# Picking the pixels of the first 128 tokens with one-hot products instead of indirect transfers, in a four-layer vision tower

## The chip, the cores and the metric

The kernel runs on one core of one Trainium2 chip. The metric is the device time of one launch in microseconds (us). PE is TensorE, PEld its weight loads, DVE VectorE, ACT ScalarE, POOL GpSimd and SP SyncE; the last of them only issues DMAs here.

## The reference, cut to what matters

The input is two images of 3 x 64 x 64 values. A tokenizer looks at them at three patch sizes (1, 2 and 4 pixels), takes the patches in the order of a Hilbert curve, given as index arrays, groups 16 of them to a token, and projects each group to 64 features. The three levels are interpolated to 256 tokens per image, put side by side and projected to 192 features:

```python
def _level(x, idx, W, b, p, gp):
    t = x.reshape(Bsz, C, h, p, h, p).transpose(0, 2, 4, 3, 5, 1).reshape(Bsz, h * h, p * p * C)
    t = t[:, idx]
    t = t.reshape(Bsz, h * h // gp, gp * p * p * C)
    return t @ W.T + b
```

At patch size 1 there are 4096 pixels per image, so 256 tokens of 16 pixels with 3 channels. Behind the tokenizer come four layers of attention and feed-forward parts, some with experts, on the 2 x 256 tokens. They are as in the reference before and after the change.

## The kernel before, in words

The program is written out by hand for each engine: the function `tower` calls the same steps on five objects, one per engine, and each object issues only its own engine's instructions, so each engine's order is the order of the steps in `tower`. Engines meet at semaphores, named in `SEMS`. A wait stops everything queued behind it on its engine.

The start of the program is `begin`, `bias_table`, `decay`, `tokens`, and then the first `settle` (a layer norm, with products in front of it that only keep TensorE at work, `run_warm`).

- `begin`: ACT issues five loads of small tables (`first`, `cols`, `rows`, `consts`, `spread`; the line of the first four is L1168, that of the last L1169), all counted on one semaphore, `small_loaded`. SP issues the load of the indices (L1902). DVE clears some tiles (L1352 to L1360).
- `bias_table`: all that follows on PE and DVE waits for `small_loaded`. PE makes one product for a table of position biases (`rel` by `buckets`, 12x512), DVE copies it to `reltab` (L1393), and SP stores that (L1908). SP's loads of weights (L1922, L1931) stand behind this store in SP's queue.
- `decay`: a chain of small DVE instructions (L1656 to L1673) with three ACT functions between them (L1219, L1221, L1223) for a later layer.
- `tokens`: POOL waits for the indices and issues 42 indirect DMAs (L1792), each of which fetches one row for each of 128 partitions: 8 for patch size 2 (`p1`), 2 for patch size 4 (`p2`), 16 for the pixels of tokens 0 to 127 (`pixels_gathered0`) and 16 for those of tokens 128 to 255 (`pixels_gathered1`). Only behind them POOL begins to split the first weights into two parts (L1831, L1833), which the first layer's products need. DVE reorders the patches (L1366), PE turns them (L684, L689), multiplies them by the weights of levels 1 and 2, interpolates, and adds up these two levels for all four tiles of 128 tokens. Then comes a loop over the two halves of each image's tokens: DVE reorders the pixels of the half (L1374), PE turns them (L719) and multiplies them twice, and DVE adds the bias and writes `h` (L1379). DVE's reorder of the second half stands behind its additions of the first.

In the profile the tiles of this part appear under the names of the buffers that they are cut from: `prob` holds the fetched and the reordered patches and pixels, `probT`, `spare` and `ctx` what is made of them, `vext` the table `first`. All of PE's products have one line, L673, because a helper issues them; a 32-bit product appears in the profile as two instructions. `run_warm` is the product bank<-consts of 128x384.

## Time and profile before

| | us |
|---|---|
| median of 3 runs | 1240.25 |
| lowest and highest run | 1232.76, 1241.15 |
| the profiled execution, its own time | 1236.58 |
| its span in the profile | 1234.6 |
| PE busy | 1112.1 (90%) |
| DVE busy | 516.5 (42%) |
| POOL busy | 482.6 (39%) |
| ACT busy | 431.4 (35%) |

The profile is of one execution. Its span leaves out 2 us before and behind the recorded part. A busy time is the sum over the whole span; in the first 60 us the shares are quite different from these, and that stretch is read by the timeline.

### The profile page before, as it was taken

To read this page: it belongs to the slowest core of one execution; us is meant where nothing else is said; L and a number is where in the kernel's file an instruction comes from. 1 tells how busy PE (TensorE), PEld (TensorE's weight loads), DVE (VectorE), ACT (ScalarE), POOL (GpSimd) and SP (SyncE) were. 2 spreads that over 40 slices of the span, in tenths; PEclk is the share of its full clock that TensorE was granted. 3 is DMA by queue.
4 is the path that set the end of the run, shared out by engine and by line. 5 is a ranking of instruction groups with operands and counts; after the bars stand their busy time and mean duration, and the time that the engine had idled before them with its cause. 6 is when DMAs were issued, how large, how long until landed. Compare 5 with 4: busy or idle time off the path is not lost. (4 is left out here: it accounts for less than half of the span.)

```text
span 1234.6 us, 17802 instructions
## 1 busy us (share of the span) xinstructions
PE 1112.1 (90%) x6656; PEld 913.4 (74%) x6656; DVE 516.5 (42%) x1716; ACT 431.4 (35%) x1090; POOL 482.6 (39%) x521
## 2 busy tenths in 40 slices
PE   3499898889899899999989989999897899888898
PEld 2267786676776789987677678998566798666787
DVE  2042636666446321124644542012655443466331
ACT  1032316548258232216725723221402211156321
POOL 6720605465455333335545543331312324244330
PEclk9998999999999999999999999999858999999999
DMA  6000430020100112332020012223000014200210
GB/s 247 3 26 30 150 125 27 2 96 2 61 30 2 63 72 90 146 110 71 2 90 1 2 52 84 90 94 100 38 2 20 20 40 137 90 1 6 85 45 14
DMA packets 21215, 72.94 MB, mean 59 GB/s; under 512 B 3166, under 2 KB 8798, under 8 KB 20874
## 3 DMA queue, kind: packets, MB, share of 16 engines
q1 hardware_dynamic: 19208, 67.32, 15.5%
q10 hardware_dynamic: 578, 4.20, 0.8%
q8 instruction: 53, 0.87, 0.3%
q0 software_dynamic: 1344, 0.30, 0.3%
q14 instruction: 32, 0.26, 0.1%
HBM read 71.38 MB, written 0.42 MB: 58 GB/s over the span
## 5 line engine op out<-in xcount | busy, mean ns | idle before, releaser
L673 PE MATMUL bank<-xs,parts 128*128 128x512 f32 (+1 forms) x1800 | 375.2, 362 | 32.2 <-DVE xs L1470 9.0
L673 PEld LDWEIGHTS bank<-xs,parts 128*128 128x128 f32 x1800 | 296.8, 191 | 94.6 <-issue 19.0
L673 PE MATMUL bank<-wts,hid 128*128 128x192 f32 (+1 forms) x1584 | 271.1, 331 | 10.7 <-ACT hid L1251 3.5
L673 PEld LDWEIGHTS bank<-wts,hid 128*128 128x128 f32 x1584 | 262.9, 193 | 19.0 <-issue 8.5
L1831 POOL TENSOR_SCALAR parts<-raw 128x1536 fp32r<-128x1536 f32 (+5 forms) x60 | 78.8, 1314 | 347.3 <-PE bank L673 127.1
L1833 POOL TENSOR_TENSOR parts<-raw,parts 128x1536 fp32r<-128x1536 f32 (+5 forms) x60 | 181.4, 3024 | 5.0
L1854 POOL TENSOR_SCALAR prob<-prob,rden 128x256 f32<-128x256 f32 x288 | 133.1, 482 | 87.5 <-DVE rden L1520 87.4
L1251 ACT ACTIVATE hid<-bank 128x512 f32<-128x512 f32 x120 | 70.5, 599 | 177.5 <-PE bank L673 177.3
L1844 POOL TENSOR_TENSOR rstd<-ve,neghalfs 128x2 f32<-128x2 f32 x40 | 28.1, 703 | 221.8 <-DVE ve L1409 116.2
L1559 DVE SCALAR_TENSOR_TENSOR x<-bank,cw,x 128x192 f32<-128x192 f32 x64 | 23.8, 413 | 182.3 <-PE bank L673 182.2
L673 PE MATMUL bank<-hid 64*128 64x256 f32 (+2 forms) x592 | 83.4, 400 | 9.3 <-ACT prob L1272 5.6
L917 PEld LDWEIGHTS bank<-consts,prob 128*128 128x128 f32 x576 | 63.3, 142 | 27.4 <-POOL prob L1854 18.0
L917 PE MATMUL bank<-consts,prob 128*128 128x128 f32 x576 | 78.3, 279 | 5.4 <-ACT probT L1144 5.4
L673 PEld LDWEIGHTS bank<-hid 64*128 64x128 f32 (+2 forms) x592 | 51.7, 185 | 35.9 <-issue 18.0
L673 PE MATMUL bank<-probT,vext 128*64 128x256 f32 (+3 forms) x724 | 74.8, 392 | 3.1 <-ACT probT L1144 1.7
L1205 ACT ACTIVATE xs<-bank,cols 128x256 fp32r<-128x256 f32 x40 | 16.8, 471 | 137.9 <-PE bank L762 137.9
L1144 ACT COPY probT<-bank 128x512 f32<-128x512 f32 x96 | 52.9, 575 | 21.8 <-PE bank L917 21.8
L1272 ACT ACTIVATE prob<-spare,nmax 128x256 f32<-128x256 f32 x96 | 48.0, 503 | 34.7 <-DVE nmax L1512 34.7
L1512 DVE CUSTOM_DVE_ANT_0 spare<-bank,bias 128x256 f32<-128x256 f32 x96 | 36.2, 418 | 56.1 <-PE bank L673 50.3
L673 PE MATMUL bank<-consts 128*128 128x384 f32 x140 | 55.2, 538 | 1.4 <-ACT spare L1325 0.8
L673 PEld LDWEIGHTS bank<-probT,vext 128*64 128x64 f32 (+2 forms) x724 | 34.9, 133 | 24.8 <-issue 11.0
L1272 ACT ACTIVATE prob<-bank,nmax 128x256 f32<-128x256 f32 x96 | 44.9, 481 | 17.4 <-DVE nmax L1515 9.9
(237 smaller groups left out, 1271.9 us busy)
## 6 DMA issues: line engine op xcount, KB each, us to landing
raw<-in_T1m_up SPq DMA_DIRECT2D x8, 768.0 KB, 5.3
raw<-in_T3m_up SPq DMA_DIRECT2D x8, 768.0 KB, 5.3
wts<-in_T1m_down SPq DMA_DIRECT2D x8, 576.0 KB, 3.8
wts<-in_T3m_down SPq DMA_DIRECT2D x8, 576.0 KB, 3.8
bias<-bias_rows SPq DMA_DIRECT2D x2, 1536.0 KB, 11.9
raw<-in_T_q SPq DMA_DIRECT2D x4, 768.0 KB, 6.4
raw<-in_T_k SPq DMA_DIRECT2D x4, 768.0 KB, 5.8
raw<-in_T_v SPq DMA_DIRECT2D x4, 768.0 KB, 4.3
```

The lines of the kernel that those rows point to most:

```text
L673: return self.pe.matmul(out, lhsT, rhs, start=first, stop=last)
L917: m = self.pe.transpose(c.bank[6 + j % 2][:, kt * SEQ + qt * P:kt * SEQ + qt * P + P], c.prob[:, j % PRING, qt, kt * P:kt * P + P], c.cons ...
L1144: copy(c.probT[:, j % TRING, :, :], c.bank[6 + j % 2][:, :].rearrange("p (k q) -> p k q", k=2)).then_inc(self.sem["pt_spread" if self.is_s ...
L1205: m = self.act.activation(dst, bank, ACT.Copy, scale=scale[:, k:k + 1])
L1251: self.act.activation(c.hid[:, e % 2, m_, :], c.bank[(self.ring + m_) % 4][:, :], func, **kw).then_inc(self.sem["hid_ready"], 1)
L1272: m = self.act.activation(c.prob[:, i % PRING, qt, :], scores, ACT.Exp, bias=c.nmax[:, i, qt:qt + 1], scale=-1.0 if bias else 1.0, accum_o ...
L1512: m = v.tensor_tensor_reduce(c.biased(i)[:, qt, :], s[:, qt, :], c.bias[:, qt, i % H, ::-1], -1.0, 3.0e38, ALU.add, ALU.min, c.nmax[:, i, ...
L1559: m = v.scalar_tensor_tensor(both[:, t, :], out[:, t, :], mode[:, 2 * half + t, :], both[:, t, :], ALU.mult, ALU.add)
L1831: self.pool.tensor_scalar(hi, raw, 1.0, 1.0, ALU.mult, ALU.mult).then_inc(self.sem["half_split"], 1)
L1833: self.pool.tensor_tensor(lo, raw, hi, ALU.subtract).then_inc(self.sem["split_ready"], 1)
L1844: self.pool.tensor_tensor(c.rstd[:, two], c.ve[:, two], c.neghalf[:, two, 0], ALU.pow).then_inc(self.sem["rstd_ready"], 1)
L1854: m = self.pool.tensor_scalar(p, p, c.rden[:, i, qt:qt + 1], 1.0, ALU.mult, ALU.mult)
```

## The change

The 16 indirect DMAs for tokens 0 to 127 are gone, and POOL issues 26 instead of 42. In their place:

- SP loads the whole of both images as one tile, `image`: 128 partitions, each with half an image row (32 places of 6 values, 3 channels of 2 images). The load is behind that of the indices.
- `consts` is the first of ACT's five loads and has its own semaphore, `ident_loaded`; `small_loaded` counts the other four.
- A new step `marks`, between `begin` and `bias_table`. DVE counts 0 to 127 along a tile in eight steps, takes row (index shifted right by 5) and place (index and 31) of each pixel from the indices, and compares them with the count: two instructions of 128x1024 for the row marks, one of 128x512 for the place marks. PE turns the 16 row marks (16 transposes, in four groups), ACT copies each group (four copies of 128x512), and PE multiplies marks and image, two products of 128x192 to each of eight banks, of which seven stand in `marks` and the eighth in the next new step, since its bank is used twice. Each product picks for 128 tokens the half row in which their pixel lies.
- A new step `picks`, between `decay` and `tokens`. DVE multiplies each bank by the place marks (eight instructions of 128x384) and adds up over the 32 places (two reductions of 128x1536 to 48 values each), which leaves the pixels in `g0`, where the indirect DMAs had put them. PE issues the eighth pair of products, and at the start of `tokens` waits for all eight multiplications.
- DVE no longer waits for fetched pixels in the first half of the loop in `tokens`; in the second it waits for the 16 fetches that are left.

The products are with zeros and ones. The new tiles lie in buffers that are not in use yet (`hid`, `bias`).

On DVE, from the end of `decay` to the two reorders of `tokens`, there stood in the kernel before (a COPY to `prob` is a reorder, one to `probT` a copy of a level's product, `inv` belongs to `decay`):

```order
L1671 RECIPROCAL inv<-inv 128x24 [waits vec_step]
L1673 TENSOR_TENSOR inv<-inv,dec 128x12 [waits vec_step]
L1673 TENSOR_TENSOR inv<-inv,dec 128x12
L1366 COPY prob<-prob 128x8x2x12 [waits patches_gathered,vec_step]
L1369 COPY probT<-bank 64x128 [waits level_ready]
L1371 COPY probT<-bank 16x128 [waits level_ready]
L1374 COPY prob<-prob 128x16x2x3 [waits pixels_gathered0]
```

And now (L1445 multiplies by the place marks, L1451 adds up, L1457, L1460, L1462 and L1466 are the four copies of before):

```order
L1765 TENSOR_TENSOR inv<-inv,dec 128x12 [waits vec_step]
L1765 TENSOR_TENSOR inv<-inv,dec 128x12
L1445 TENSOR_TENSOR hid<-bank,hid 128x384 [waits rows_picked,vec_step]
L1445 TENSOR_TENSOR hid<-bank,hid 128x384 [waits rows_picked] x3
L1451 TENSOR_REDUCE prob<-hid 128x48 [waits picked]
L1445 TENSOR_TENSOR hid<-bank,hid 128x384 [waits rows_picked,vec_step]
L1445 TENSOR_TENSOR hid<-bank,hid 128x384 [waits rows_picked] x3
L1451 TENSOR_REDUCE prob<-hid 128x48 [waits picked]
L1457 COPY prob<-prob 128x8x2x12 [waits patches_gathered,vec_step]
L1460 COPY probT<-bank 64x128 [waits level_ready]
L1462 COPY probT<-bank 16x128 [waits level_ready]
L1466 COPY prob<-prob 128x16x2x3
```

Ten instructions stand between `decay` and the reorder of the patches, where none stood.

On PE, at the very start, the kernel before has the product for the bias table first (bank<-vext,cols), and then the patches:

```order
L673 MATMUL bank<-vext,cols 12x512 [waits consts_ready,small_loaded]
L684 MATMUL bank<-consts,prob 96x128 [waits patches_ordered]
L684 MATMUL bank<-consts,prob 96x128
L689 MATMUL bank<-consts,prob 48x128 x4
L673 MATMUL bank<-vext,probT 64x64 [waits patches_copied]
L673 MATMUL bank<-vext,probT 64x64 x3
```

Now 16 transposes of marks and 14 products of marks and image stand ahead of it, of which these are the last five (the product for the bias table is the one to bank0, the eighth pair the one to bank5):

```order
L701 MATMUL bank2<-hid,bias 128x192
L701 MATMUL bank3<-hid,bias 128x192 [waits marks_copied]
L701 MATMUL bank3<-hid,bias 128x192
L701 MATMUL bank4<-hid,bias 128x192 [waits marks_copied]
L701 MATMUL bank4<-hid,bias 128x192
L701 MATMUL bank0<-vext,cols 12x512 [waits consts_ready,small_loaded]
L701 MATMUL bank5<-hid,bias 128x192 [waits picked]
L701 MATMUL bank5<-hid,bias 128x192
L736 MATMUL bank7<-consts,prob 96x128 [waits patches_ordered,picked]
L736 MATMUL bank7<-consts,prob 96x128
```

The product for the bias table has moved behind the picks of seven banks, and the patches behind all multiplications of DVE.

```diff
@@ -356,7 +377,7 @@
 
     def tokens(self):
         self._tokens()
-        self.raised(pixels_gathered0=16 * 16, pixels_gathered1=16 * 16, patches_gathered=16 * 10, pixels_ordered=2,
+        self.raised(pixels_gathered=16 * 16, patches_gathered=16 * 10, pixels_ordered=2,
                     patches_ordered=1, patches_turned=2,
                     patches_copied=2, level_ready=2, level_copied=2, grids_ready=2, grids_copied=2, pixels_turned=2,
                     pixels_copied=2, first_ready=2, first_copied=2, tokens_ready=2)
...
@@ -659,6 +682,11 @@
     return slice(kt * step, step + kt * P), slice(kt * P, SEQ)
 
 
+def pick_bank(k):
+
+    return (5, 6, 7, 1, 2, 3, 4, 5)[k]
+
+
 def tile_of(bank2, t):
 
     return bank2[t // 2][:, (t % 2) * D:(t % 2) * D + D]
...
@@ -675,10 +703,34 @@
     def _weights(self, n, views, sem, k):
         self.pe.wait_ge(self.sem[sem], self.at(sem, k))
 
+    def _marks(self):
+        c = self.c
+        self.pe.wait_ge(self.sem["ident_loaded"], self.at("ident_loaded"))
+        for q in range(4):
+            self.pe.wait_ge(self.sem["rows_marked"], self.at("rows_marked", q // 2 + 1))
+            for j in range(4):
+                m = self.pe.transpose(c.bank[1 + q][:, j * P:j * P + P], c.rowmark[:, 4 * q + j, :], c.const("ident"))
+            m.then_inc(self.sem["rows_turned"], 1)
+        self.pe.wait_ge(self.sem["image_loaded"], self.at("image_loaded"))
+        for k in range(7):
+            self.pe.wait_ge(self.sem["marks_copied"], self.total["marks_copied"] + (k // 2 + 1 if k < 3 else 4))
+            self.pick(k)
+
+    def pick(self, k):
+        c = self.c
+        for j in range(2):
+            m = self.mm(c.bank[pick_bank(k)][:, j * D:j * D + D], c.rowmarkT[:, 2 * k + j, :], c.image, True, True)
+        m.then_inc(self.sem["rows_picked"], 1)
+
+    def _picks(self):
+        self.pe.wait_ge(self.sem["picked"], self.at("picked", 1))
+        self.pick(7)
+
     def _tokens(self):
         c, b = self.c, self.c.bank
         I = c.const("ident")
 
+        self.pe.wait_ge(self.sem["picked"], self.at("picked"))
         self.pe.wait_ge(self.sem["patches_ordered"], self.at("patches_ordered", 1))
         for i in range(B):
             m = self.pe.transpose(b[7][0:KC, i * P:i * P + P], c.g1r[:, i * KC:i * KC + KC], I)
...
@@ -1163,11 +1215,19 @@
 
     def _begin(self):
         c = self.c
-        for dst, name in ((c.first, "first"), (c.cols[:, :], "cols"), (c.rows[:, :], "rows"),
-                          (c.consts[:, :], "consts")):
+        self.act.dma_start(c.consts[:, :], c.ins["consts"][:, :]).then_inc(self.sem["ident_loaded"], 16)
+        for dst, name in ((c.first, "first"), (c.cols[:, :], "cols"), (c.rows[:, :], "rows")):
             self.act.dma_start(dst, c.ins[name][:, :]).then_inc(self.sem["small_loaded"], 16)
         self.act.dma_start(c.spread[:, :], c.ins["spread"][:, :].to_broadcast([P, c.spread.shape[1]])).then_inc(
             self.sem["small_loaded"], 16)
+
+    def _marks(self):
+        c = self.c
+        for q in range(4):
+            self.act.wait_ge(self.sem["rows_turned"], self.at("rows_turned", q + 1))
+            self.act.activation(c.rowmarkT[:, 4 * q:4 * q + 4, :], c.bank[1 + q][:, :].rearrange("p (g t) -> p g t", g=4),
+                                ACT.Copy).then_inc(self.sem["marks_copied"], 1)
+        self.act.wait_ge(self.sem["ident_loaded"], self.at("ident_loaded"))
 
     def _tokens(self):
         c, b = self.c, self.c.bank
...
@@ -1360,6 +1420,37 @@
         v.memset(c.euler[:, :, :], float(np.e)).then_inc(self.sem["consts_ready"], 1)
         self.dve.wait_ge(self.sem["consts_ready"], self.at("consts_ready", 1))
 
+    def _marks(self):
+        c, v = self.c, self.dve
+        self.v(v.memset(c.count[:, 0:1], 0.0))
+        for w in (1, 2, 4, 8, 16, 32, 64):
+            self.v(v.tensor_scalar(c.count[:, w:2 * w], c.count[:, 0:w], float(w), None, ALU.add))
+        self.dve.wait_ge(self.sem["idx_loaded"], self.at("idx_loaded"))
+        v.tensor_scalar(c.place[:, 0, :], c.idx[:, 0:16], 5, None, ALU.logical_shift_right)
+        self.v(v.tensor_scalar(c.place[:, 1, :], c.idx[:, 0:16], 31, None, ALU.bitwise_and))
+        self.v(v.tensor_copy(c.placef[:, :, :], c.place[:, :, :]))
+        for q in range(2):
+            g = slice(8 * q, 8 * q + 8)
+            v.tensor_tensor(c.rowmark[:, g, :], c.count.unsqueeze(1).to_broadcast([P, 8, P]),
+                            c.placef[:, 0, g].unsqueeze(2).to_broadcast([P, 8, P]), ALU.is_equal).then_inc(
+                self.sem["rows_marked"], 1)
+        self.v(v.tensor_tensor(c.colmark, c.count[:, 0:32].unsqueeze(1).to_broadcast([P, 16, 32]),
+                               c.placef[:, 1, :].unsqueeze(2).to_broadcast([P, 16, 32]), ALU.is_equal))
+        self.dve.wait_ge(self.sem["ident_loaded"], self.at("ident_loaded"))
+
+    def _picks(self):
+        c, v = self.c, self.dve
+        for k in range(8):
+            self.dve.wait_ge(self.sem["rows_picked"], self.at("rows_picked", k + 1))
+            v.tensor_tensor(c.picked[:, k, :].rearrange("p (g n x) -> p g n x", g=2, n=6),
+                            c.bank[pick_bank(k)][:, 0:2 * D].rearrange("p (g x n) -> p g n x", g=2, n=6),
+                            c.colmark[:, 2 * k:2 * k + 2, :].unsqueeze(2).to_broadcast([P, 2, 6, 32]),
+                            ALU.mult).then_inc(self.sem["picked"], 1)
+            if k % 4 == 3:
+                self.dve.wait_ge(self.sem["picked"], self.at("picked", k + 1))
+                self.v(v.tensor_reduce(c.g0[:, 2 * k - 6:2 * k + 2, :],
+                                       c.picked[:, k - 3:k + 1, :].rearrange("p k (m x) -> p (k m) x", x=32), AX.X, ALU.add))
+
     def _tokens(self):
         c, v, b = self.c, self.dve, self.c.bank
         self.dve.wait_ge(self.sem["patches_gathered"], self.at("patches_gathered", 16 * 10))
...
@@ -1370,7 +1461,8 @@
-            self.dve.wait_ge(self.sem[f"pixels_gathered{half}"], self.at(f"pixels_gathered{half}", 16 * 16))
+            if half:
+                self.dve.wait_ge(self.sem["pixels_gathered"], self.at("pixels_gathered", 16 * 16))
...
@@ -1786,8 +1878,7 @@
         self.pool.wait_ge(self.sem["idx_loaded"], self.at("idx_loaded"))
 
         for dst, src, at, n, done in ((c.g1, "p1", 32, 8, "patches_gathered"), (c.g2, "p2", 40, 2, "patches_gathered"),
-                                      (c.g0[:, 0:16, :], "p0", 0, 16, "pixels_gathered0"),
-                                      (c.g0[:, 16:32, :], "p0", 16, 16, "pixels_gathered1")):
+                                      (c.g0[:, 16:32, :], "p0", 16, 16, "pixels_gathered")):
             for j in range(n):
                 g.indirect_dma_start(dst[:, j, :], None, c.ins[src][:, :],
                                      bass.IndirectOffsetOnAxis(ap=c.idx[:, at + j:at + j + 1], axis=0)).then_inc(
...
@@ -1900,6 +1991,8 @@
     def _begin(self):
         c = self.c
         self.sp.dma_start(c.idx[:, :], c.ins["idx"][:, :].bitcast(U32)).then_inc(self.sem["idx_loaded"], 16)
+        self.sp.dma_start(c.image, c.ins["p0"][:, :].rearrange("(y x) n -> y (x n)", y=P)).then_inc(
+            self.sem["image_loaded"], 16)
 
     def _bias_table(self):
...
@@ -1981,8 +2074,10 @@
 def tower(s, stop=99):
     c = s.c
     s.begin()
+    s.marks()
     s.bias_table()
     s.decay()
+    s.picks()
     s.tokens()
     if stop == 0: return s.store()
```

## Rows read from the trace of the kernel before

**Rows 1.** The head of the page: span, busy time and share of each engine.
```profile
span 1234.6 us, 17802 instructions
PE 1112.1 (90%) x6656; PEld 913.4 (74%) x6656; DVE 516.5 (42%) x1716; ACT 431.4 (35%) x1090; POOL 482.6 (39%) x521
```
**Rows 2.** Waits from 0 to 68 us: who waited for whom, total, times, longest.
```profile
DVE prob L1374 <- DMA prob<-in_p,idx: 19.3, 2, 12.1
```
**Rows 3.** Timeline: start, length, engine, line, what; POOL's fetches and the splits behind.
```profile
5.30 1.21 POOL L1792 DMA_INDIRECT prob<-in_p,idx  x1 [4.87 <-DMA idx<-in_idx]
6.82 0.95 POOL L1792 DMA_INDIRECT prob<-in_p,idx  x1 [0.30 <-issue]
...
56.87 0.94 POOL L1792 DMA_INDIRECT prob<-in_p,idx  x1 [0.30 <-issue]
57.94 1.50 POOL L1831 TENSOR_SCALAR parts<-raw 128x1536 fp32r<-128x1536 f32 x1
```
**Rows 4.** Timeline, 13.8 to 22 us: bias table, decay, patches.
```profile
13.81 1.87 PE L673 MATMUL bank<-vext,cols 32*12 32x512 f32 x2 [13.81 <-DMA spread<-in_spread]
14.77 0.17 DVE L1389 TENSOR_REDUCE qkbias<-cols 128x3 f32<-128x12 f32 x1
14.97 0.30 DVE L1390 TENSOR_SCALAR qkbias<-qkbias 128x3 f32<-128x3 f32 x1
15.79 0.68 DVE L1393 COPY reltab<-bank 12x512 f32<-12x512 f32 x1 [0.32 <-PE bank L673]
20.66 0.25 DVE L1673 TENSOR_TENSOR inv<-inv,dec 128x12 f32<-128x12 f32 x2
21.72 0.26 DVE L1366 COPY prob<-prob 128x192 f32<-128x192 f32 x1 [0.81 <-DMA prob<-in_p,idx]
```
**Rows 5.** Timeline of PE alone, 22 to 68.5 us.
```profile
22.04 0.66 PE L684 MATMUL bank<-consts,prob 128*96 128x128 f32 x2 [6.35 <-DVE prob L1366]
22.49 1.06 PE L689 MATMUL bank<-consts,prob 128*48 128x128 f32 x4
...
24.53 7.01 PE L673 MATMUL bank<-vext,spare 48*16 48x64 f32 x64
...
36.53 5.48 PE L673 MATMUL bank<-vext,ctx 64*128 64x192 f32 x16 [0.77 <-ACT ctx L1184]
...
63.89 4.63 PE L673 MATMUL bank<-consts 128*128 128x384 f32 x8
```
**Rows 6.** Timeline of DVE: reorder and additions of both halves.
```profile
39.11 0.22 DVE L1374 COPY prob<-prob 128x96 f32<-128x96 f32 x1 [7.26 <-DMA prob<-in_p,idx]
46.39 0.62 DVE L1379 TENSOR_TENSOR h<-bank,spread 128x192 f32<-128x192 f32 x2 [7.06 <-PE bank L673]
59.08 0.42 DVE L1374 COPY prob<-prob 128x96 f32<-128x96 f32 x1 [12.07 <-DMA prob<-in_p,idx]
64.00 0.62 DVE L1379 TENSOR_TENSOR h<-bank,spread 128x192 f32<-128x192 f32 x2 [4.50 <-PE bank L673]
```
**Rows 7.** Groups by shape, whole span: DVE and ACT; count, busy us, mean ns.
```profile
L1552 DVE TENSOR_TENSOR x<-x,bank 128x384 f32<-128x384 f32 x22 | 12.1, 552 | 62.8 <-PE bank L673 62.6
L1679 DVE TENSOR_REDUCE ss<-bias 128x24 f32<-128x384 f32 x4 | 2.2, 545 | 0.0
L1536 DVE TENSOR_TENSOR x<-x,spread 128x768 f32<-128x768 f32 x4 | 3.8, 959 | 0.1
L1631 DVE SCALAR_TENSOR_TENSOR hid<-hid,consts 128x1536 f32<-128x1536 f32 x2 | 6.0, 3033 | 0.0
L1251 ACT ACTIVATE hid<-bank 128x512 f32<-128x512 f32 x120 | 70.5, 599 | 177.5 <-PE bank L673 177.3
```
**Rows 8.** Groups by shape on PE, 80 to 200 us.
```profile
L673 PE MATMUL bank<-wts,hid 128*128 128x192 f32 x144 | 24.0, 326 | 1.0 <-DVE h L1559 1.0
```
**Rows 9.** Windows 22:46.4 and 59.5:64: length, busy PE, PEld, DVE, ACT, POOL, clock, DMA.
```profile
22.00:46.40 24.40, 22.14 (x110) 16.58 (x110) 0.79 (x4) 3.18 (x6) 18.61 (x20) 1.00 0.25 82
59.50:64.00 4.50, 3.41 (x9) 1.69 (x9) 0.01 (x1) 0.85 (x2) 4.40 (x3) 1.00 0.07 8
```

More of the change, by code:

```diff
@@ L124 @@
 split_ready hi_ready lo_ready turned_odd root_ready mixed qk_normed gaps_cleared grouped ungrouped
-small_loaded consts_ready idx_loaded pixels_gathered0 pixels_gathered1 patches_gathered pixels_ordered patches_ordered patches_turned patches_copied
+small_loaded ident_loaded image_loaded consts_ready idx_loaded pixels_gathered rows_marked rows_turned marks_copied rows_picked picked patches_gathered pixels_ordered patches_ordered patches_turned patches_copied
 level_ready level_copied grids_ready grids_copied pixels_turned pixels_copied first_ready first_copied tokens_ready rel_product rel_copied rel_stored bias_loaded
@@ L208, in __init__ @@
         self.yT = self.ctx[0:64, :, :].rearrange("p t n -> p (t n)")[:, 0:3 * TOK].rearrange("p (l t) -> p l t", l=3)
+        flat = self.hid[:, :, :, :].rearrange("p a c t -> p (a c t)")
+        self.count = flat[:, 0:P]
+        self.rowmark = flat[:, P:17 * P].rearrange("p (g r) -> p g r", g=16)
+        self.colmark = flat[:, 17 * P:21 * P].rearrange("p (g x) -> p g x", g=16)
+        self.picked = flat[:, 21 * P:45 * P].rearrange("p (k n) -> p k n", k=8)
+        self.image = flat[:, 45 * P:45 * P + D]
+        self.rowmarkT = self.bias[:, :, :, :].rearrange("p q h k -> p (q h k)")[:, 0:16 * P].rearrange(
+            "p (g t) -> p g t", g=16)
+        self.place = sb("place", [P, 2, 16], U32)
+        self.placef = sb("placef", [P, 2, 16])
         self.qkbias = sb("qkbias", [P, 2, 6])
@@ L345, in begin, with marks, picks @@
         self._begin()
-        self.raised(small_loaded=80, idx_loaded=16, consts_ready=1)
+        self.raised(small_loaded=64, ident_loaded=16, image_loaded=16, idx_loaded=16, consts_ready=1)
+    def marks(self):
+        self._marks()
+        self.raised(rows_marked=2, rows_turned=4, marks_copied=4)
+    def picks(self):
+        self._picks()
+        self.raised(rows_picked=8, picked=8)
     def decay(self):
@@ L603, in _begin, with _marks, _picks @@
     def _begin(self): pass
+    def _marks(self): pass
+    def _picks(self): pass
     def _decay(self): pass
```

## The prediction, made before the changed kernel ran

> **What bounds the kernel now.** The head of the page comes first: PE is busy for 1112.1 of 1234.6 us [rows 1], so nearly everywhere a change pays only if it takes work or waiting from PE. The exception is the start. In the list of waits of the first 68 us the longest real one is that of DVE's reorder of pixels for indirect DMAs, 19.3 us in two waits, 12.1 the longer [rows 2]. The timeline shows why: POOL issues 42 fetches in one row, the first at 5.30 us, the last at 56.87, each 0.95 us with 0.30 us between, so 1.25 us apiece, and only at 57.94 starts on the first weights [rows 3].
>
> The timelines of PE and DVE show what that row of fetches holds up and what it doesn't. The patches are reordered at 21.72 us [rows 4], PE begins at 22.04 [rows 5], and DVE writes the first half of `h` at 46.39 [rows 6]. In between PE is nearly always at work, and DVE's reorder of the first pixels at 39.11 came before PE wanted them. So the first half isn't bound by its 16 fetches. The second half is: its reorder waits 12.07 us for DMA, until 59.08, and 4.92 us later, at 64.00, its additions start [rows 6]. From there the first layer goes on. The change is therefore worth the difference between 64.00 and the time at which this last pair of additions now starts. Behind it nothing is edited, so I carry that difference to the end.
>
> **What is removed.** 16 fetches by 1.25 us are 20.0 us of POOL. The last fetch would be issued at 36.9, its data reordered from 39.1 at the earliest, and POOL's splits start at 37.9. That is the largest gain there could be, 20 us. From there on the second half no longer waits for fetches, if something else is later; and it is. In the kernel before, the second reorder would, without its DMA wait, stand right behind the additions of the first: 46.39 + 0.62 = 47.0, so even with fetches that cost nothing the additions start at 47.0 + 4.7 = 51.7 us, with the 4.92 shortened by 0.2 as the reorder at 39.11 took 0.22 and not 0.42 [rows 6]. From the reorder of the patches at 21.72 to this point are 30.0 us, a chain through PE, ACT and DVE that the change doesn't touch. Of the 20 us, 12.3 are left (64.00 - 51.7), and each us by which the patches' reorder starts later takes one off.
>
> **What is added, up to the bias table.** DVE counts in eight small steps; a dependent small step takes about 0.2 us (14.77 to 14.97 [rows 4]), so it is done at about 3.5 us. Before the indices land at 5.3 [rows 3] this costs nothing. Then two small steps and a cast, 0.6 us, and a row mark instruction of 1024 elements. A TENSOR_TENSOR of 768 takes 0.959 us, one of 384 0.552 [rows 7]: 1.06 ns an element and 0.15 us, which gives 1.23 us for 1024 and 0.7 for the place marks. So marks are ready at 7.1 and 8.4. PE's transposes run 0.225 us apart at that stage (22.04 to 22.49 for two [rows 5]): 16 of them are 3.6 us, with the wait for the second half of the marks the last ends at 10.7. Of ACT's copies (0.599 us [rows 7]) only the last, ready near 11.4, could be waited for, and PE has three pairs ready by then.
>
> Seven pairs of products of 128x192 are 28 instructions in the profile. Such an instruction has two prices. Sixteen took 5.48 us between 36.5 and 42, that is 0.342 each [rows 5], and 144 took 24.0 us later, 0.167 each [rows 8]. These are TensorE's levels of 1.2 and 2.4 GHz. The column of the granted clock says 1.00 for the first of these stretches [rows 9], so here the durations decide. All at the lower level cost 9.6 us, all at the upper 4.7. The eight keeping-busy products at 63.89 took 4.63 us [rows 5], less than 0.64 each (2 x 384 columns at 1.2 GHz, by the same scale) and more than 0.32, so PE rises inside such a run; I take the middle, 7.1 us. The picks end at 17.8 (15.4 to 20.3). The bias product comes behind them: it took 1.87 us at the lower level [rows 4], half of it at the upper, so it ends at 18.7 (16.3 to 22.2) instead of 15.68. Its operands landed at 13.81 and are no longer what it waits for. I expect `reltab` to be copied 3.0 us later (0.6 to 6.5), at 18.8. Everything behind it on DVE, and SP's store and its loads of weights, moves with it. The loads have time: the first weights were split at 57.94 and are now wanted from 37.9.
>
> The Trainium skill, "TensorE: Matmul & The Clock Gate", Part 4, says that transposes don't count as busy for TensorE's clock in the way products do. By it the 16 transposes don't prepare the clock, and the picks start at the lower level, as I assume. If they did prepare it, the sum would be 2.4 us less, the lower end above.
>
> **What is added, between decay and patches.** `decay` ends on DVE at 20.91, now 23.9. Then come eight multiplications of 128x384 out of a bank, 0.552 each [rows 7], with gaps 4.6 us, and two reductions of 1536 elements. One of 384 took 0.545 [rows 7]; with the same 1.06 ns per further element that is 1.76 each, with the semaphore steps 3.7 for both. Together 8.3 us. The reorder of the patches starts at 32.2, 10.5 us later than at 21.72; the fetches for it, done by 21.7, no longer matter. The dearest rows that come near are a two-operand instruction of 1536 elements at 3.033 us [rows 7], which would make each reduction 1.3 us dearer, and its 2 ns an element, on the multiplications, 0.35 us each: 5.4 us more in all. I see no reason for less than 8.3. The eighth pair of products is issued when the first multiplication is through, long before DVE wants it, and costs nothing.
>
> **Sum.** The last additions start at 32.2 + 30.0 = 62.2 us instead of 64.00: 1.8 us earlier. With the ends of the products' price that is 4.2 us earlier to 1.7 us later; with the dearer DVE, 7 us later. The stretch after 64 gains nothing of its own: POOL's splits, begun at 57.94 and now near 37.9, are for products that PE can make only behind the additions and the norm. The image load (128 rows of 192 values) lies beside the loads of the tables, which are far larger, and I cost it at nothing. Against the profiled execution, 1236.6 us for a span of 1234.6, this is 1234.8. The median of the runs shown, 1240.25, is 3.7 above that execution; the change carried over to it gives 1238.4.
>
> **Rivals.**
>
> *The new work in front costs more than the wait was worth (slower).* Break-even is a start of the patches' reorder at 21.7 + 12.3 = 34.0 us. At 32.2 this is near. PE at the lower level through all picks (bias product done at 22.2) takes it to 35.7, and half of the DVE surcharge, 2.7, to 38.4: the additions at 68.4 are 4.4 us late, 1244.6 us. For it: every PE instruction from 22 to 64 us ran at the lower level [rows 5]. Against it: the picks fill all 128 rows of the array, those didn't, and the full ones at 63.89 did rise.
>
> *The tokens meet a warm TensorE (much faster).* PE is busy for 22.14 + 3.41 = 25.6 us in the two stretches between 22 and 64 in which it works [rows 9]. Half would go, 12.8 us; with my 1.8 that is 1225.7. For it speaks that PE now works from 7 to 19 us. Against it: PE then has only one pair of products until 32, and 7.01 us of unbroken work from 24.53 didn't raise it, as the 0.342 us behind it show [rows 5]. The same page, Part 1, says that sustained activity releases the clock and idleness lowers it again. Taken by busy time alone, it would have the tokens' products fast, in both kernels; the trace of before doesn't agree (0.342 us [rows 5]).
>
> *The picks are hidden and the row of fetches is all that counts.* Then the whole 20 us are gained up to the limit of 12.3, 1228. It needs the picks to lie beside something on DVE; DVE's order puts them between `decay` and the patches, with no wait there to fill except the 0.81 us before 21.72 [rows 4].
>
> *The change doesn't do what it says:* the second half still waits for its fetches. They land by 39 and are wanted at 57.5, so no.
>
> **How the numbers follow.** The forecast, 1.8 us less with its own range of -4 to +2, has a chance of 0.68; the slower rival 0.24; a warm TensorE 0.05; hidden picks 0.03. A measurement of this kernel can tell about 1%, 12.4 us. The first case and the slower rival both lie inside. Warm TensorE is just outside, and I give half of the hidden picks to it: faster 0.06. Slower by over 1% needs more than both prices of the slower rival at their full size, 0.02. Same is 0.92. The range goes from the warm case's side, 1229.5, to the slower rival with its full price, 1246, since the runs shown differ by 8 us among themselves.
>
> **What would show it.** The profile of the changed kernel should have POOL's first split at 37.9; the bias product's end between 16.3 and 22.2 with the 28 pick instructions at 0.17 to 0.34 us; the ten DVE instructions 8.3 us long; the patches' reorder near 32.2; no DMA wait before the second pixel reorder, and the last additions near 62.2, 30.0 us behind the patches. I am wrong if the tokens' 16 products of 192 columns take 0.17 us each, if the picks' multiplications cost over 0.6 us, if the bias product ends outside its bounds, or if the time after the last additions doesn't stay at 1170.6 us: the work there is the same, but TensorE's clock there isn't mine to forecast.

## The result, and the profile of the changed kernel

The median went from 1236.85 us (20 runs, 1224.82 to 1241.58) to 1226.21 us (20 runs, 1219.10 to 1238.38). The ratio is 0.9923, with a 95% interval of 0.9900 to 0.9947: faster, by 0.8%. The forecast was 1238.4 us, 1.8 us less than the 1240.25 us of the three runs then at hand, in a range from 1229.5 to 1246; the measured time lies 3.3 us below the range. The kernel before itself came out 3.4 us lower over 20 runs than over those three. The two profiled spans differ by 14.8 us (1234.6 and 1219.8). How much of all this is the change's own is the question of what follows.

The timeline of the changed kernel's start (start us, length, engine, line, what) has the rows that answer to [rows 3 to 6]:

```profile
4.06 1.21 POOL L1883 DMA_INDIRECT prob<-in_p,idx  x1 [3.62 <-DMA idx<-in_idx]
5.58 1.98 POOL L1883 DMA_INDIRECT prob<-in_p,idx  x1 [0.30 <-issue]
...
5.75 3.65 PE L712 MATMUL bank<-consts,hid 128*128 128x128 f32 x16 [5.75 <-DVE hid L1434]
...
9.19 5.65 PE L701 MATMUL bank<-hid,bias 128*128 128x192 f32 x28
...
14.00 0.20 DVE L1478 MEMSET cols<- 64x3 f32 x6 [6.66 <-DMA spread<-in_spread]
...
14.77 1.02 PE L701 MATMUL bank<-vext,cols 32*12 32x512 f32 x2
...
15.90 0.68 DVE L1485 COPY reltab<-bank 12x512 f32<-12x512 f32 x1 [0.25 <-PE bank L701]
...
20.62 0.25 DVE L1765 TENSOR_TENSOR inv<-inv,dec 128x12 f32<-128x12 f32 x2
20.91 1.95 DVE L1445 TENSOR_TENSOR hid<-bank,hid 128x384 f32<-128x384 f32 x4
...
22.90 1.75 DVE L1451 TENSOR_REDUCE prob<-hid 128x48 f32<-128x1536 f32 x1
...
28.46 0.40 DVE L1457 COPY prob<-prob 128x192 f32<-128x192 f32 x1
...
37.63 1.49 POOL L1922 TENSOR_SCALAR parts<-raw 128x1536 fp32r<-128x1536 f32 x1
...
43.48 5.48 PE L701 MATMUL bank<-vext,ctx 64*128 64x192 f32 x16 [0.77 <-ACT ctx L1244]
...
53.33 0.62 DVE L1471 TENSOR_TENSOR h<-bank,spread 128x192 f32<-128x192 f32 x2 [14.12 <-PE bank L701]
...
58.56 0.62 DVE L1471 TENSOR_TENSOR h<-bank,spread 128x192 f32<-128x192 f32 x2 [4.49 <-PE bank L701]
```

The reader should follow four times. The bias table is copied at 15.90 us, against 15.79 before [rows 4]: the picks on PE in front of it hardly delay it. The patches are reordered at 28.46, against 21.72: this is what the picks on DVE cost. The last additions start at 58.56, 30.1 us behind the patches, and against 64.00 before [rows 6]. Between 53.33 and 58.56 DVE waits for PE, no longer for a DMA. So 5.4 us were gained up to this point, and 9.4 us of the 14.8 lie behind it, where the code is the same in both kernels.

Where in the rest? The stretch that differs is that of the decayed heads of the third layer's attention, products with 32 rows. Windows of the kernel before over it, and of the changed kernel, say why (length, busy time of PE, PEld, DVE, ACT and POOL, granted clock, DMA share, GB/s). Before:

```profile
896.00:926.00 30.00, 27.83 (x255) 19.65 (x254) 18.11 (x56) 2.43 (x7) 3.41 (x2) 0.57 0.01 2
```

and after:

```profile
889.00:910.00 21.00, 17.27 (x255) 12.72 (x255) 17.79 (x56) 2.31 (x7) 3.41 (x2) 1.00 0.01 2
```

It is the same work, 255 instructions of PE, in 9 us less, as the granted clock was 1.00 (2.4 GHz) throughout in one and 0.57 in the other (1.2 GHz for most of it). From the first product of 32 rows to the first keeping-busy product behind the heads it took 29.6 us before and 20.7 us after; the heads are measured so from here on.

### The profile page after: what moved, and what is told of

It reads as the page before. It is cut to its first block and busy times, and to the rows that moved or that the text cites. A ratio compares the mean times of both kernels' runs of the same rounds, so it can differ in the third digit from the quotient of the medians.

```text
span 1219.8 us, 17919 instructions
## 1 busy us (share of the span) xinstructions
PE 1107.4 (91%) x6704; PEld 913.7 (75%) x6704; DVE 529.4 (43%) x1740; ACT 434.7 (36%) x1095; POOL 467.5 (38%) x505
## 5 line engine op out<-in xcount | busy, mean ns | idle before, releaser
L701 PE MATMUL bank<-wts,hid 128*128 128x192 f32 (+1 forms) x1584 | 268.5, 330 | 10.7 <-ACT hid L1311 3.5
L701 PE MATMUL bank<-probT,vext 128*64 128x256 f32 (+3 forms) x724 | 71.6, 368 | 3.8 <-ACT probT L1196 1.7
```

What stands on the lines that cost most here:

```text
L701: return self.pe.matmul(out, lhsT, rhs, start=first, stop=last)
```

## The experiments

Two questions were open. Is the gain behind the additions the change's doing? And which term of the forecast for the start was off (28.5 and not 32.2 us for the patches)?

**The same kernel again.** No edit, 12 runs, a new profile.

> The changed kernel, run once more with its trace, to see whether the part of the gain that lies behind the last additions of the tokens (14.8 us in the two profiled spans, of which 5.4 lie ahead of these additions) is the change's. Theory A (the clock in the heads of the third layer's attention is a lottery in each execution, which the change doesn't touch): the stretch from that layer's first 32-row products to the keeping-busy products behind them takes 20.7 us in some executions and up to 29.6 in others, in both kernels, and the gain over the kernel before comes out between 5 and 11 us with the draw. Rival B (the change moved the later work to a place where TensorE keeps its upper level): the stretch takes 20.7 us again, and the gain is near 10 us again.

The last additions, and the window over the decayed heads, in this profile:

```profile
58.25 0.62 DVE L1471 TENSOR_TENSOR h<-bank,spread 128x192 f32<-128x192 f32 x2 [4.50 <-PE bank L701]
893.00:923.00 30.00, 27.83 (x254) 19.71 (x254) 18.06 (x55) 2.33 (x7) 3.40 (x2) 0.57 0.00 1
```

The changed kernel fell to the lower level there too, and lost the 9 us. Its last additions started at 58.25, so the start was the same, and the rest took 9.0 us longer than in its first profile (span less that start: 1170.2 against 1161.2; the kernel before had 1170.6). The median was 1229.70, the ratio 0.9969 (0.9931 to 1.0007). Rival B falls: the change doesn't make the kernel hold the clock there.

**And a third time**, beside the last experiment below.

> The changed kernel a third time, beside the one above on the same chip. The last additions at 58.2 to 58.6 us again. By the lottery theory the gain over the kernel before lies between 3 and 11 us, and its mean over the three sets of runs comes to 5.4 to 7 us; the kernel above is 7 us faster than this one, give or take 2. By the rival (the change holds the clock later on) the gain is near 10 us.

The last additions at 57.95, median 1232.73 us, ratio 1.0000 (0.9969 to 1.0030); in the profile the heads ran at the lower level again. This gain, 1.6 us between the medians, was below the range that I gave for it. Over the three sets the changed kernel's 44 runs have a mean of 1229.5 us (standard error 0.7), and 71 runs of the kernel before in the same three sets have 1234.6 (0.7; one run of 1622.84 is left out). The difference is 5.1 us, near what the start gives (5.4 to 6.1 by the three profiles, against 64.00; the same start of the kernel before took 64.47 us in `before_held`, so each of these is good to half a us) and just under the 5.4 to 7 us expected for the mean. If all runs were independent, its error would be 1.0. They aren't quite: the three sets by themselves give 8.7, 3.2 and 1.8 us between means, each with an error of 1.4 to 1.6, which is further apart than such errors explain, and it is the changed kernel's mean that moves (1226.8, 1230.9, 1232.7). By the spread of the three the error is about 2 us, an estimate. So the runs don't contradict the 5.4 to 6.1 us of the start, but it is the profiles that show them.

**Keep TensorE busy in the heads.** One product that only keeps it at work, ahead of each pair of scores, in the changed kernel (`held`) and in the kernel before (`before_held`):

```diff
             if i < n:
+                if i >= 6:
+                    self.pe.wait_ge(self.sem["pt_copied"], self.at("pt_copied", i + 2 - SRING))
+                    self.run_warm(1, i % SRING)
                 self.decayed_scores(i)
```

> The changed kernel, with one keeping-busy product of 128x384 ahead of each pair of scores in the decayed heads of the third layer, from the fourth pair on. It costs PE 10 x 0.32 us at the upper level, some of it in gaps, so about 2 to 3 us. If the lottery sits in this stretch (theory A), TensorE doesn't fall there any more, the runs lie within some 5 us of each other instead of 19, and the median is near 1223 to 1225 us. Rival B expects the changed kernel not to have fallen there in most runs, so only the 2 to 3 us are seen: about 1229.

> The kernel before with the same keeping-busy products. Theory A: with the lottery out of both, this one is 5.4 us slower than the changed kernel with them, and faster than the kernel before by some 4 to 6 us (median near 1229 to 1231). Rival B: the difference between the two held kernels stays at 9 to 10 us, or the held kernel before is no faster than the kernel before.

Neither came out as expected. The window over the heads in the profile of `held`, and PE there, at the lower level (902.18) and at the upper (912.89):

```profile
890.50:924.30 33.80, 31.38 (x272) 19.13 (x272) 18.07 (x55) 2.31 (x7) 3.41 (x2) 0.75 0.00 1
902.18 1.65 PE L701 MATMUL bank<-consts 128*128 128x384 f32 x2
903.76 1.65 PE L701 MATMUL bank<-hid,bias 32*128 32x256 f32 x8
...
912.89 0.81 PE L701 MATMUL bank<-consts 128*128 128x384 f32 x2
913.63 0.92 PE L701 MATMUL bank<-hid,bias 32*128 32x256 f32 x8
```

The heads took 33.7 us, longer than without. Two things were behind this. First, TensorE fell all the same, but it came back while the heads still ran: in `held` the granted clock was at the lower level from 894.5 to 912.0 us and at the upper one from then on, in `before_held` from 905.1 to 908.6 us, and again from 0.6 us before the end (27.6 us for the heads, granted clock 0.93). In the six profiles without these products in which it fell in the heads, it stayed at the lower level to their end. Second, the products were dearer than I had put them. One of them is two instructions, and what comes next starts 0.74 to 0.85 us later at the upper level (912.89 to 913.63, for one) and 1.58 us at the lower; I had put 0.32, the price of one instruction. Nine of them (I had counted ten) are then about 7 us at the upper level, an estimate from these starts, and not 2 to 3. The means say that they cost 2.9 us in the changed kernel, with an error of 1.7, and 2.2 us in the kernel before, with the same error: less than 7 us, as would follow if they gave a part back in clock.

Medians were 1234.62 and 1235.99 us, against 1234.00 for the kernel before. The difference of the two held kernels was 1.4 us between medians, 2.4 between means with an error of 1.8. It isn't 9 or 10, which again speaks against rival B, but it can't tell 5 from 2. The other sign that I had named for rival B, a held kernel before that is no faster than the kernel before, did come, and the price of the products is enough to explain it.

**The start without picks.** The changed kernel without marks, picks and the 16 fetches; the pixels of the first 128 tokens of each image are set to 0.5, so they are left out.

```diff
-    s.marks()
     s.bias_table()
     s.decay()
-    s.picks()
     s.tokens()
...
+        v.memset(c.g0[:, 0:16, :], 0.5)
```

> The changed kernel without marks, picks and the 16 fetches of the first 128 tokens: their pixels are set to 0.5, so the first half of the tokens is left out of the computation. What is left of the start is the chain behind the patches. I expect the patches' reorder at 20.2 to 21.7 us instead of 28.5 and the last additions 30.1 us behind it, at 50.3 to 51.8 instead of 58.6 in the changed kernel: 6.8 to 8.3 us faster than the changed kernel. The rival, that POOL's remaining fetches (the last issued at 36.6) or its first split of weights (ended at 44.2) come to bound the start, expects the last additions at 53 us or later.

```profile
21.15 0.26 DVE L1459 COPY prob<-prob 128x192 f32<-128x192 f32 x1
...
51.06 0.62 DVE L1473 TENSOR_TENSOR h<-bank,spread 128x192 f32<-128x192 f32 x2 [4.50 <-PE bank L701]
```

Patches reordered at 21.15, last additions at 51.06 us. The chain behind the patches takes 29.9 us and nothing of POOL bounds it. The limit of 51.7 us in the forecast was right within 0.6 us. The median was 1223.34 us over 6 runs, ratio 0.9899 (0.9840 to 0.9959), and 6.4 us below the changed kernel's in the same set (8.0 between means), where I had expected 6.8 to 8.3.

**The constants loaded fourth.** The order of the loads as in the kernel before:

```diff
-        self.act.dma_start(c.consts[:, :], c.ins["consts"][:, :]).then_inc(self.sem["ident_loaded"], 16)
         for dst, name in ((c.first, "first"), (c.cols[:, :], "cols"), (c.rows[:, :], "rows")):
             self.act.dma_start(dst, c.ins[name][:, :]).then_inc(self.sem["small_loaded"], 16)
+        self.act.dma_start(c.consts[:, :], c.ins["consts"][:, :]).then_inc(self.sem["ident_loaded"], 16)
```

> The changed kernel with the load of the constants fourth among ACT's loads, as in the kernel before, with its own semaphore as now. The transposes then start when it lands, near 9 us instead of 5.75, the seven pairs end near 18, and the bias product is late. If the order of PE decides once its cover is gone, the bias table is copied near 19.1 instead of 15.9 and the last additions start near 61.8. If the product still hides behind the loads, both stay at 15.9 and 58.6.

The timeline of this kernel:

```profile
5.51 1.21 POOL L1883 DMA_INDIRECT prob<-in_p,idx  x1 [5.08 <-DMA idx<-in_idx]
...
9.23 3.68 PE L712 MATMUL bank<-consts,hid 128*128 128x128 f32 x16 [9.23 <-DMA consts<-in_consts]
...
12.69 5.40 PE L701 MATMUL bank<-hid,bias 128*128 128x192 f32 x28
...
19.15 0.68 DVE L1485 COPY reltab<-bank 12x512 f32<-12x512 f32 x1 [3.31 <-PE bank L701]
...
31.89 0.26 DVE L1457 COPY prob<-prob 128x192 f32<-128x192 f32 x1
...
61.86 0.62 DVE L1471 TENSOR_TENSOR h<-bank,spread 128x192 f32<-128x192 f32 x2 [4.49 <-PE bank L701]
```

Transposes wait for the constants until 9.23, the picks end at 18.1, and now DVE waits 3.31 us for the bias product: the order on PE decides once its cover is gone. All comes 3.3 us later than in the changed kernel. With 61.86 us this kernel is the one that I had computed (62.2), by chance even in the bias table (19.15 against 18.8).

**The kernel before with the constants first.** One edit in the other direction:

```diff
-        for dst, name in ((c.first, "first"), (c.cols[:, :], "cols"), (c.rows[:, :], "rows"),
-                          (c.consts[:, :], "consts")):
+        for dst, name in ((c.consts[:, :], "consts"), (c.first, "first"), (c.cols[:, :], "cols"),
+                          (c.rows[:, :], "rows")):
```

> The kernel before with one edit: the constants are the first of ACT's loads. If the order of the loads made the indices land earlier (first fetch at 4.06 instead of 5.30 us), the fetches start near 4.1 here too and the last additions near 62.8 instead of 64.0. If the landing time has another cause (the run, or the image load), they stay at 5.3 and 64.0.

```profile
3.96 1.21 POOL L1792 DMA_INDIRECT prob<-in_p,idx  x1 [3.53 <-DMA idx<-in_idx]
...
62.52 0.62 DVE L1379 TENSOR_TENSOR h<-bank,spread 128x192 f32<-128x192 f32 x2 [4.49 <-PE bank L673]
```

First fetch at 3.96 us and last additions at 62.52, 1.5 us before those of the kernel before. This is one profile of one execution, as is that of `ident_late`. With the first four loads in this order the indices land 1.3 us earlier, without any picks.

**Decay out of the way.** DVE and ACT do the decay inside `tokens`, DVE behind the reorder of the first pixels and ACT behind the copies of the grids; the picks stay where they are (`decay_late`), or go ahead of the bias table as well (`picks_early`):

```diff
     s.marks()
+    s.picks()
     s.bias_table()
-    s.decay()
-    s.picks()
     s.tokens()
```

> The changed kernel with decay moved as above and the picks left behind the bias table. Theory: the patches' reorder moves up by just what decay took on DVE between the bias table and the picks, 4.3 us (16.6 to 20.9), to 24.1 to 24.2, and the last additions to 54.2 to 54.4. If instead the decay chain takes ACT's time in the gap, the additions come more than 30.2 us behind the reorder.

> The changed kernel with its steps in another order: DVE's picks stand ahead of the bias table, in the time in which DVE waits for the tables (7.3 to 14.0 us), and decay stands on DVE behind the reorder of the first pixels and on ACT behind the two copies of the grids, where both wait for PE. My theory, that the picks' 7.6 us and the decay's 5 us on DVE are all that delays the patches, expects the reductions done at 18.0, the patches' reorder at 20.2 to 21 and the last additions at 50.3 to 51.1 us, 7.5 to 8 earlier than in the changed kernel, as without picks. The rival, that the decay in the gap delays ACT's copy of the first pixels or that DVE can't keep up with PE's picks, expects the additions at 53 or later.

In `decay_late` the patches were reordered at 23.50 us and the additions started at 54.59, 31.1 behind; in `picks_early` at 21.35 and 53.49, 32.1 behind. The patches moved as expected, within 0.7 us, but 1 to 2 us were lost behind them. The timeline of `picks_early` shows where:

```profile
38.20 2.07 DVE L1760 TENSOR_SCALAR dec<-dec 128x12 f32<-128x12 f32 x1
38.74 1.49 POOL L1926 TENSOR_SCALAR parts<-raw 128x1536 fp32r<-128x1536 f32 x1
...
40.32 3.42 POOL L1928 TENSOR_TENSOR parts<-raw,parts 128x1536 fp32r<-128x1536 f32 x1
...
40.55 3.69 DVE L1763 TENSOR_SCALAR cum<-dec,consts 128x12 f32<-128x12 f32 x2 [0.28 <-ACT dec L1283]
...
43.71 0.51 POOL L1926 TENSOR_SCALAR parts<-raw 128x384 fp32r<-128x384 f32 x1
...
44.28 0.22 ACT L1285 ACTIVATE df<-cum 128x24 f32<-128x24 f32 x1 [2.46 <-DVE cum L1763]
44.41 0.36 ACT L1250 ACTIVATE probT<-bank 48x256 f32<-48x256 f32 x1
...
44.82 1.11 PE L702 MATMUL bank<-probT,vext 48*64 48x256 f32 x2 [2.58 <-ACT probT L1250]
```

One instruction of 12 elements lasts 2.07 us, a row of two lasts 3.69 us, and each ends when a split of POOL's ends. ACT's last step of the decay waits for them, ACT's copy of the first pixels is queued behind it, and PE waits 2.58 us for that copy instead of 0.47. The rival of my expectation was right in its effect, a late copy of the first pixels by ACT; what made DVE's chain late, the meeting with POOL's splits, I hadn't named.

**Decay between the copies of the levels.** As `picks_early`, with `self._decay()` on DVE behind its first copy of a level's product and on ACT ahead of the grids, where POOL only issues fetches.

> The picks ahead of the bias table, and decay moved once more: on DVE between its copies of the two levels' products, where it waited 6.7 us for PE, and on ACT ahead of the grids, where it waited 9.7 us. POOL only issues fetches there. If POOL's two splits of the first weights are what stretched the decay's small DVE instructions to 2.07 and 3.69 us (they ended with the splits), they are back at 0.17 to 0.4 us here, nothing is held up, and the last additions start 30.1 us behind the patches' reorder, at 50.9 to 51.5 us: 7 us ahead of the changed kernel. If decay's place among the picks was the cause in another way (ACT's table loads), the additions stay over 52.5.

```profile
20.29 0.24 DVE L1459 COPY prob<-prob 128x192 f32<-128x192 f32 x1
...
25.87 0.54 DVE L1762 TENSOR_SCALAR cum<-dec,consts 128x12 f32<-128x12 f32 x2 [0.71 <-ACT dec L1283]
...
50.30 0.62 DVE L1474 TENSOR_TENSOR h<-bank,spread 128x192 f32<-128x192 f32 x2 [4.49 <-PE bank L702]
```

The two instructions that had taken 3.69 us take 0.54 again, the chain is 30.0 us, and the last additions start at 50.30, 0.6 us before the earliest that I had expected: 7.7 us ahead of the changed kernel in the same set, 13.7 ahead of the kernel before as first profiled. The median is 1224.44 us, against 1232.73 for the changed kernel beside it and 1234.29 for the kernel before; the ratio to the latter is 0.9911 (0.9871 to 0.9950). This is the best version found. `picks_early` had 0.9934 (0.9905 to 0.9963) and `decay_late` 0.9933 (0.9897 to 0.9970); these intervals overlap, and it is the time of the last additions that ranks the three.

## Why the prediction was wrong

**What bounded the start.** Right: I had put the limit of the gain at 12.3 us; it is 12.9, and the rest of the 20 us of fetches is covered by the chain behind the patches. `no_picks` shows the limit (51.06 against 51.7), and the chain took 29.9 to 30.1 us wherever nothing was put into it.

**The tokens at the lower level.** Right. The 16 products took 5.48 us as before, and 38 us of the changed kernel's start had a granted clock of 0.50 by its window. (The window of before says 1.00 for the same durations [rows 9]; the forecast went by the durations, and this row bears that out.)

```profile
20.00:58.00 38.00, 26.62 (x121) 19.28 (x122) 10.26 (x21) 4.06 (x9) 19.63 (x19) 0.50 0.27 92
```

The rival of a warm TensorE falls by this row. That the measured median, 1226.2 us, stands beside this rival's 1225.7 is chance.

**The start up to the bias table.** This is the step that failed in the mechanism: the term "the picks end at 17.8, the bias table is copied 3.0 us later" was 2.9 us too dear (15.90 us measured, 18.8 forecast). Two sizes were off. The picks began at 9.19 us and not at 10.7. I took the landing of the indices from the kernel before, 5.3 us, although the change also puts another load in front; they landed 1.2 us earlier, and `before_consts_first` shows that the order of the loads alone does that (1.3). And the 28 instructions of the picks took 5.65 us, not the 7.1 of the middle, near the upper level (4.93 and 4.98 in the other two profiles of this kernel). That is the lower end of the forecast, the case of a TensorE that the transposes had prepared. By the two prices, 0.342 and 0.167 us, some 6 of the 28 ran at the lower level in the first profile and 1 or 2 in the others, an estimate; whether the transposes had raised it or the first products did, no run here tells. So PE reached the bias product at 14.77, when its tables had just come, at 14.0. I had written that the product no longer waits for its operands; that is so, but PE came only 0.8 us behind them, and the product, now at the upper level, made that up (1.02 us against 1.87). Nearly all of the new work on PE was hidden behind the wait for the tables. In `ident_late` it wasn't.

**Picks on DVE.** Right mechanism, 8.3 us forecast, 7.55 measured (20.91 to 28.46). Reductions took the 1.75 us that the straight line from a 384-element row gave; the multiplications took 0.487 us each in a row of four and not the 0.552 plus gap of the row of before. Together with the 2.9 us above this is the difference of 3.7 us in the patches' start (28.46 against 32.2), and so in the last additions (58.56 against 62.2).

**Nothing behind the additions.** Right for the mean, as far as the runs can tell, but this is where the number left its range. The start alone, 3.6 us better than forecast, would have given 1234.8. The other 8.6 us are of two kinds. The median of before over three runs was 3.4 us above that over 20. And the gain in this set was 10.6 us between medians where the start gives 5.4; the other sets, with the same change and 5.8 and 6.1 us in the start, gave 4.3 and 1.6. I had said that the clock there isn't mine to forecast, and then carried the forecast over to the median of three runs, with a range that didn't allow for either.

The profiles show how much one execution can draw. In the ten profiles without added products the heads took one of two times, 20.7 us (four of them) or 29.5 to 29.8 (six). The kernel before, of which there are two among these, the second with the constants first, had one of each. But the heads aren't the only stretch that draws. The time behind the last additions without the heads was 1140.5 us in the first profile of the changed kernel and in `again`, and 1141.0 in the kernel before, so for these the heads are the whole difference. It was 1145.4 to 1146.8 in the other three profiles with fast heads. All in all the time behind the last additions was 1161.2 us in the first profile of the changed kernel and 1166.1 to 1172.6 in the other eleven, so the 14.8 us between the two first spans were a lucky draw. That some executions fall and others don't is shown; what decides it in an execution, and why the sets of runs differ as they do, was not found.

**The slower rival** had its break-even at a patches' start of 34.0 us. The changed kernel was 5.5 us away from it; `ident_late`, with 31.9, was 2.1 away. (For both prices in full this rival's own figures give 1247.3 us, not the 1246 at which the range was closed.)

## What to carry to other kernels

When a change replaces waits by work, look for the gap in which the new work would cost nothing: here DVE still waited 6.7 us for tables while its picks stood behind that wait, and moving them into it, with one old chain out of the way, gave more (7.7 us at the last additions) than the change itself (5.4 to 6.1). When a change reorders loads, take no landing time from before for anything that follows. And before a gain of under 1% is believed, compare the times of one event just behind the edited part in several profiles; the medians of this kernel wander by more than the edit is worth.

## What the runs showed of the hardware that was not expected

Small DVE instructions of 12 elements, of which one takes 0.17 to 0.23 us and a row of two 0.54 us in `decay_between`, stretched while POOL worked on tiles of 1536 elements: one to 2.07 us and the two to 3.69 us in `picks_early`, one to 3.15 us in `decay_late`. The reverse shows at the start of the changed kernel: POOL's second fetch, issued at 5.58 us, took 1.98 us instead of 0.95 while DVE compared marks (from 4.38 us on, in instructions of 1024 elements with two operands). In `no_picks`, which has the load order of the change and no marks, that fetch took 0.95 us.

The Trainium skill, "SBUF — State Buffer", section "SBUF: two separate sides", tells of one pair of ports that DVE and POOL share, for DVE instructions in a two-port mode and, against a POOL instruction that reads SBUF, for those with two inputs from SBUF; whichever of the two engines starts first holds the pair for its whole instruction while the other stands still. By that, a DVE instruction held up by POOL ends when POOL's does, and so it is in the traces: 40.27 and 44.24 us against 40.23 and 44.22 in `picks_early`, 43.15 against 43.11 in `decay_late`. In the last two of these three POOL's instruction had begun first (40.32 against 40.55, and 39.69 against 40.00); the row of two in `picks_early` ends with the second of the two POOL instructions that it meets. The first in `picks_early` began, by its record, 0.5 us ahead of POOL's split, when POOL was at its last fetch; which of the two held the ports first can't be seen there. No run here shows the ports themselves.

Nine full products of 128 rows among those of 32 rows didn't prevent TensorE's fall in the heads, in either profile that has them. With them it was back at its upper level after 3.5 and 17.5 us, where it stayed at the lower level for about 26 us, to the end of the heads, in the six profiles without them in which it fell.
